# Expert tiles: gate and up computed with the weights stationary, from a ring of copied weights

### What does this kernel compute?

```python
def geglu(x, w1, w2, w3):
    return jax.nn.gelu(x @ w1, approximate=False) * (x @ w2) @ w3
xf = x.reshape(-1, C)                      # 2048 tokens, C = 128
shared = geglu(xf, w1s, w2s, w3s)          # inner width 512
idx = jnp.argmax(xf @ Wg, axis=-1)
final = jnp.zeros_like(xf)
for e in range(N_EXPERTS):                 # 8
    y = geglu(xf, W1[e], W2[e], W3[e])
    final = final + jnp.where((idx == e)[:, None], y, 0.0)
return (shared + final).reshape(B, T, C)
...
x = x + attn_a(layernorm(x))
x = x + ffn(layernorm(x))
x = x + attn_b(layernorm(x))
x = x + ffn(layernorm(x))
```

### Which lines change?

Gate and up are turned round: for each of four pieces of 128 inner columns the expert's weights are stationary and the tile's 128 tokens move, so their results lie with the inner index on the partitions. turn_hidden, hidden_columns and the tile ehT are gone, and down takes the hidden block as product leaves it, one tile back instead of two. ScalarE copies the 128x1024 gate and up weights of each tile's expert from w12 to a ring of four (wnow), two tiles ahead; it reads the expert from registers itself, and TensorE does so only in down. The first two copies stand among the gelus of the shared chunk 2.

```diff
+        def load_word(eng, s):
+
+            return eng.value_load(eword[0:1, bass.ds(s, 1)], min_val=0, max_val=NE ** 6 - 1)
+
+        def expert_of(word, j):
+
+            return (word // NE ** j) % NE
...
-        eg, eh, ehT, er = cut(2, CH), cut(2, CH), cut(2, CH), cut(SLOT_TILES, D)
+        eg, eh, wnow, er = cut(2, CH), cut(2, CH), cut(4, 2 * INTER), cut(SLOT_TILES, D)
...
-        e_hturn, e_hcol = per_layer("e_hturn", st, 2), per_layer("e_hcol", st, 2)
+        e_wgate = per_layer("e_wgate", st)
...
-                def gate(s, k, e):
+                def gate(s, k):
                     pe.wait_ge(e_col[f].sem, e_col[f].item(s))
                     pe.wait_ge(e_gelu[f].sem, e_gelu[f].spare(s, 2))
-                    nc.tensor.matmul(PS[:, k % 2], xrT[:, k], w12[:, e, 0:INTER],
-                                     start=True, stop=True).then_inc(e_gate[f].sem, 1)
-
-                def up(s, k, e):
+                    pe.wait_ge(e_wgate[f].sem, e_wgate[f].item(s))
+                    for j in range(KI):
+                        ins = nc.tensor.matmul(PS[:, k % 2, j * P:(j + 1) * P], wnow[:, k, j * P:(j + 1) * P], xrT[:, k],
+                                               start=True, stop=True)
+                    ins.then_inc(e_gate[f].sem, 1)
+
+                def up(s, k):
                     pe.wait_ge(e_hid[f].sem, e_hid[f].spare(s, 2))
-                    nc.tensor.matmul(PS[:, 2 + k % 2], xrT[:, k], w12[:, e, INTER:2 * INTER],
-                                     start=True, stop=True).then_inc(e_up[f].sem, 1)
-
-                def turn_hidden(s, k):
+                    for j in range(KI):
+                        ins = nc.tensor.matmul(PS[:, 2 + k % 2, j * P:(j + 1) * P],
+                                               wnow[:, k, INTER + j * P:INTER + (j + 1) * P], xrT[:, k],
+                                               start=True, stop=True)
+                    ins.then_inc(e_up[f].sem, 1)
+
+                def down(s, k, e):
                     pe.wait_ge(e_hid[f].sem, e_hid[f].item(s))
-                    pe.wait_ge(e_hcol[f].sem, e_hcol[f].spare(s, 2))
-                    for j in range(KI):
-                        ins = nc.tensor.transpose(PS[:, 4 + k % 2, j * P:(j + 1) * P],
-                                                  eh[:, k % 2, j * P:(j + 1) * P], ident)
-                    ins.then_inc(e_hturn[f].sem, 1)
-
-                def down(s, k, e):
-                    pe.wait_ge(e_hcol[f].sem, e_hcol[f].item(s))
                     pe.wait_ge(e_row[f].sem, e_row[f].spare(s, 1))
                     for j in range(KI):
-                        ins = nc.tensor.matmul(PS[:, 7, 0:P], ehT[:, k % 2, j * P:(j + 1) * P],
+                        ins = nc.tensor.matmul(PS[:, 7, 0:P], eh[:, k % 2, j * P:(j + 1) * P],
                                                w3t[:, e, j], start=(j == 0), stop=(j == KI - 1))
                     ins.then_inc(e_out[f].sem, 1)
-
-                def expert_of(word, j):
-
-                    return (word // NE ** j) % NE
 
                 def step(i, k, word, j0, s_min=None):
 
                         turn_in(s + 1, (k + 1) % 4)
                     enters = free_run or s_min < SLOT_TILES
                     if enters:
-                        gate(s, k % 4, expert_of(word, k - j0))
-                    if free_run or s_min >= 2:
-                        down(s - 2, (k - 2) % 4, expert_of(word, k - 2 - j0))
-                    if enters:
-                        up(s, k % 4, expert_of(word, k - j0))
-                    if free_run or 1 <= s_min < SLOT_TILES + 1:
-                        turn_hidden(s - 1, (k - 1) % 4)
-
...
-                    dve.wait_ge(e_hturn[f].sem, e_hturn[f].spare(s, 2))
+                    dve.wait_ge(e_out[f].sem, e_out[f].spare(s, 2))
...
-                    if s_min is None or s_min >= 2:
-                        out_rows(s - 2)
                     if s_min is None or s_min < SLOT_TILES:
                         product(s, k % 4)
+                    if s_min is None or s_min >= 1:
+                        out_rows(s - 1)
...
+                def place_weights(s, k, e):
+
+                    nc.scalar.copy(wnow[:, k, 0:2 * INTER], w12[:, e, 0:2 * INTER]).then_inc(e_wgate[f].sem, 1)
+
+                def shared_gelu(c, word=None):
                     for k in range(KI):
                         n = c * KI + k
                         act.wait_ge(f_gate[f].sem, f_gate[f].item(n))
                         act.wait_ge(f_hid[f].sem, f_hid[f].spare(n, 2))
                         nc.scalar.activation(gk[:, k % 2], PS[:, k % 2], ACT.Gelu).then_inc(f_gelu[f].sem, 1)
-
-                with act.Fori(0, NC - 1) as c:
+                        if word is not None and k % 2 == 0:
+                            place_weights(k // 2, k // 2, expert_of(word, k // 2))
+
+                with act.Fori(0, NC - 2) as c:
                     shared_gelu(c)
+                act.wait_ge(f_experts[f].sem, f_experts[f].item(0))
+                shared_gelu(NC - 2, load_word(act, 0))
 
                 def gelu(s, k):
                     act.wait_ge(e_gate[f].sem, e_gate[f].item(s))
                     act.wait_ge(e_hid[f].sem, e_hid[f].spare(s, 2))
                     nc.scalar.activation(eg[:, k % 2], PS[:, k % 2], ACT.Gelu).then_inc(e_gelu[f].sem, 1)
 
-                def hidden_columns(s, k):
-                    act.wait_ge(e_hturn[f].sem, e_hturn[f].item(s))
-                    act.wait_ge(e_out[f].sem, e_out[f].spare(s, 2))
-                    nc.scalar.copy(ehT[:, k % 2], PS[:, 4 + k % 2]).then_inc(e_hcol[f].sem, 1)
-
+                word = load_word(act, 0)
                 gelu(0, 0)
-                with act.Fori(0, (SLOT_TILES - 1) // 4) as i:
+                place_weights(2, 2, expert_of(word, 2))
+                with act.Fori(0, (SLOT_TILES - 3) // 4) as i:
+                    word = load_word(act, i * 4 + 1)
                     for k in range(1, 5):
                         gelu(i * 4 + k, k)
-                        hidden_columns(i * 4 + (k - 1), k - 1)
-                for s in range(1 + (SLOT_TILES - 1) // 4 * 4, SLOT_TILES + 1):
-                    if s < SLOT_TILES:
-                        gelu(s, s)
-                    hidden_columns(s - 1, s - 1)
+                        place_weights(i * 4 + (k + 2), (k + 2) % 4, expert_of(word, k + 1))
+                word = load_word(act, SLOT_TILES - 4)
+                for s in range(1 + (SLOT_TILES - 3) // 4 * 4, SLOT_TILES):
+                    gelu(s, s)
+                    if s + 2 < SLOT_TILES:
+                        place_weights(s + 2, (s + 2) % 4, expert_of(word, s + 2 - (SLOT_TILES - 4)))
                 shared_gelu(NC - 1)
 
             if last_phase >= 2:
```

More of the change, by code:

```diff
@@ L646, in step @@
                     if enters:
-                        gate(s, k % 4, expert_of(word, k - j0))
-                    if free_run or s_min >= 2:
-                        down(s - 2, (k - 2) % 4, expert_of(word, k - 2 - j0))
-                    if enters:
-                        up(s, k % 4, expert_of(word, k - j0))
-                    if free_run or 1 <= s_min < SLOT_TILES + 1:
-                        turn_hidden(s - 1, (k - 1) % 4)
-                def load_word(s):
-                    return pe.value_load(eword[0:1, bass.ds(s, 1)], min_val=0, max_val=NE ** 6 - 1)
+                        gate(s, k % 4)
+                        up(s, k % 4)
+                    if free_run or s_min >= 1:
+                        down(s - 1, (k - 1) % 4, expert_of(word, k - 1 - j0))
                 pe.wait_ge(f_experts[f].sem, f_experts[f].item(0))
-                word = load_word(0)
+                word = load_word(pe, 0)
                 for k in range(KI):
@@ L670, in ffn @@
                 with pe.Fori(0, (SLOT_TILES - 2) // 4) as i:
-                    word = load_word(i * 4)
+                    word = load_word(pe, i * 4)
                     for k in range(2, 6):
                         step(i, k, word, 0)
-                word = load_word(SLOT_TILES - 4)
-                for s in range(2 + (SLOT_TILES - 2) // 4 * 4, SLOT_TILES + 2):
+                word = load_word(pe, SLOT_TILES - 4)
+                for s in range(2 + (SLOT_TILES - 2) // 4 * 4, SLOT_TILES + 1):
                     step(0, s, word, SLOT_TILES - 4, s)
@@ L1309, in _ @@
             for sig in [a_qk, a_gate, a_y, s_exp, s_col, t_exp] + \
-                    [s[0] for s in (f_gelu, e_gelu, e_hcol)]:
+                    [s[0] for s in (f_gelu, e_gelu)]:
                 act.sem_inc(sig.sem, sig.start)
@@ L1365, in ffn @@
                 nc.scalar.copy(lgT, PS[:, 6]).then_inc(f_lgcols[f].sem, 1)
-                def shared_gelu(c):
+                def place_weights(s, k, e):
+                    nc.scalar.copy(wnow[:, k, 0:2 * INTER], w12[:, e, 0:2 * INTER]).then_inc(e_wgate[f].sem, 1)
+                def shared_gelu(c, word=None):
                     for k in range(KI):
@@ L1492, in _ @@
```

(2 more changed lines are left out.)

### What does the profiler show before the change?

The page is one execution under the profiler, slowest core; times in us unless marked ns, Lnnn a source line. Parts: engine busy times, 40 slices in busy tenths (PEclk is TensorE's granted clock), DMA queues, the critical chain, the costliest instruction groups (busy, mean ns, idle before and its releaser), DMA issues.

```text
span 611.8 us, 13465 instructions
## 1 busy us (share of the span) xinstructions
PE 537.3 (88%) x4010; PEld 354.4 (58%) x4011; DVE 388.2 (63%) x1017; ACT 333.7 (55%) x722; POOL 169.9 (28%) x231
## 2 busy tenths in 40 slices
PE   2999667997999987577999999999985997999987
PEld 1422144554666654366888777887864554666654
DVE  4699945752333327894999999999965651333334
ACT  6311057331333336784999999999977331333331
POOL 0377710071232230373021212122110063132330
PEclk9999967998999999895999999999998997999999
DMA  8970000013111008475744314412000013111104
GB/s 295 352 133 0 1 1 1 1 52 50 35 41 31 27 6 169 149 221 176 261 121 132 85 54 118 122 56 79 3 2 1 1 44 53 34 34 37 29 8 139
DMA packets 79500, 48.25 MB, mean 79 GB/s; under 512 B 11284, under 2 KB 75722, under 8 KB 79460
## 3 DMA queue, kind: packets, MB, share of 16 engines
q1 hardware_dynamic: 76968, 43.58, 25.5%
q0 software_dynamic: 2496, 4.22, 2.1%
HBM read 32.11 MB, written 16.58 MB: 80 GB/s over the span
## 4 chain that ended last, share of the span: by engine, by line
PE 63%; DVE 17%; issue 9%; ACT 8%; DMA 1%; POOL 1%; DVEq 0%; ACTq 0%; SPq 0%; POOLq 0%
PE PS L793 8%; PE PS L630 8%; PE PS L610 7%; PE PS L615 7%; PE PS L810 5%; PE PS L538 4%; PE PS L622 3%; ACT xn L1325 3%; DVE PS L939 3%; PE PS L545 3%; PE PS L750 3%; DVE arena L948 2%; PE PS L769 2%; PE PS L550 2%; PE PS L755 2%
## 5 line engine op out<-in xcount | busy, mean ns | idle before, releaser
L1447 ACT ACTIVATE xT<-PS,nmax 128x256 f32<-128x256 f32 x256 | 101.3, 489 | 12.6 <-DVE nmax L1229 11.6
L1522 POOL DMA_INDIRECT token_out<-arena,slot_ids x46 | 45.2, 982 | 129.2 <-DVE arena L1104 129.2
L1225 DVE TENSOR_REDUCE mxs<-PS 128x4 f32<-128x1024 f32 x64 | 78.4, 1224 | 2.2
L1454 ACT COPY arena<-PS 128x512 f32<-128x512 f32 x128 | 70.7, 626 | 0.6 <-PE PS L793 0.6
L793 PE MATMUL PS<-C,xT 128*128 128x128 f32 x512 | 69.9, 280 | 1.1 <-ACT arena L1454 0.9
L1385 ACT COPY arena<-PS 128x512 f32<-128x512 f32 x46 | 27.0, 586 | 79.6 <-PE PS L622 79.6
L630 PEld LDWEIGHTS PS<-w3t,arena 128*128 128x128 f32 x368 | 44.5, 191 | 34.6 <-issue 34.6
L1104 DVE COPY arena<-PS 128x128 f32 (+1 forms) x46 | 13.4, 292 | 79.8 <-PE PS L630 79.8
L793 PEld LDWEIGHTS PS<-C,xT 128*128 128x128 f32 x512 | 56.0, 143 | 6.1 <-ACT xT L1447 1.0
L630 PE MATMUL PS<-w3t,arena 128*128 x368 | 52.6, 286 | 3.2 <-ACT arena L1385 3.2
L1516 POOL DMA_INDIRECT slot_rows<-xn,slotu x32 | 31.1, 971 | 82.6 <-DVE slotu L1059 73.5
(11 more groups left out here) (153 smaller groups left out, 1002.1 us busy)
## 6 DMA issues: line engine op xcount, KB each, us to landing
arena<-query_parts SPq DMA_DIRECT2D x96, 128.0 KB
query_parts<-arena SPq DMA_DIRECT2D x12, 384.0 KB, 3.6
w<-w_dram SPq DMA_DIRECT2D x2, 2048.0 KB, 14.2
arena<-key_parts SPq DMA_DIRECT2D x24, 128.0 KB
slot_rows<-crow SPq DMA_DIRECT2D x2, 1483.5 KB, 11.9
arena<-slot_rows SPq DMA_DIRECT2D x46, 64.5 KB, 1.8
w3t<-w_dram SPq DMA_DIRECT2D x8, 256.0 KB, 5.9
arena<-token_out SPq DMA_DIRECT2D x8, 256.0 KB, 3.6
```

The lines of the kernel that those rows point to most:

```text
L1225: nc.vector.tensor_reduce(mxs[:, k % 2], main, AX_X, ALU.max).then_inc(s_max.sem, 1)
L1447: nc.scalar.activation(pr[:, k % 2, a], main[:, a], ACT.Exp, scale=SCALE, bias=nmax[:, (k // HG) % 2, h:h + 1]).then_inc(s_exp.sem, 1)
L1454: nc.scalar.copy(prT[:, k % 2, 2 * a:2 * a + 2].rearrange("p a t -> p (a t)"), PS[:, 5 + a])\
L1522: pool.indirect_dma_start(token_out[:, :], bass.IndirectOffsetOnAxis(ap=slot_ids[:, s:s + 1], axis=0), er[:, s], None, bounds_check=TOK - ...
```

### How fast was the old version?

| what | value |
|---|---|
| time, median of 3 | 616.01 us (614.9 to 616.83) |
| the profiled execution: its time, its span | 613.98 us, 611.8 us |
| TensorE busy, share of the span | 537.3 us, 88% |
| VectorE, ScalarE, GpSimd busy | 388.2, 333.7, 169.9 us |
| granted TensorE clock, 175 to 200 us and 535 to 570 us (tiles of the two layers) | 1.00 of full speed |
| ScalarE copy of the hidden block, 128x512, one of 46 | 586 ns |
| ScalarE gelu of a tile, 128x512, one of 46 | 597 ns |
| VectorE product of a tile, one of 46 | 688 ns |

### What happened to the run time?

New time over old: 0.958, so faster.

The changed kernel took 589.81 us (median of 4, 588.02 to 591.67) against 615.54 us before (median of 4): a ratio of 0.958, 95% interval 0.955 to 0.960, or 25.7 us less. The profiled spans are 585.9 and 611.8 us, 25.9 apart. The forecast of 598 us (591 to 607) had the direction right and the gain too small by 8.2 us.

A forecast was written before the change was run, and what follows sets the result against it. TensorE was taken to bound the expert tiles: a step falling from 3.34 to about 2.95 us, 46 tiles at 0.37 to 0.39 us giving about 17.5 us, plus 2 us from the drain; 598 us predicted, range 591 to 607.

The forecast's parts named there:

- the sum: Expert tiles on TensorE: new step of 0.11 + 0.92 + 0.92 + 0.95 = 2.90 us, about 2.95 with some issue.
- TensorE sets the pace: Expert tiles: one group of matmuls starts where the one before ends; the step was 3.34 us before the change.
- the gain reaches the end whole: Shared block behind the tiles and stores follow TensorE's end, so the gain arrives whole, less a microsecond or two.
- ScalarE's copy of the weights lies off the path: Expert tiles: 128x1024 copy at most 1.2 us, 1.8 us with gelu in a 2.9 us step, two tiles ahead.
- cutting gate and up in four pieces: Gate and up on TensorE: a weight load ahead of every pass makes each grow by 0.03 to 0.09 us.
- The step that failed: Price of a load-and-pass group on TensorE: seen as 0.95 us for down, 0.89 in the shared block; gate and up 0.92.
- TensorE would lose less time to issue: Expert step: about 0.1 us was issue or waiting; less expected, as only down still reckons an expert's address on TensorE.
- The drain: Pipeline's end drains one step earlier: down's 3.2 us of waits over both layers nearly all go; say 2 us.
- The way to slower: Weight loads not hidden behind 128-column matmuls: 0.14 us per load and pass, step 3.5 us, about 624 us; slower 0.06.

### Why was the prediction right in direction and its gain too small?

The main cause of the measured gain is that TensorE, which sets the pace of the 46 expert tiles, takes 2.82 us for a tile instead of 3.34. 46 times 0.515 us are 23.7 of the 25.7 us. Two things make it: the four transposes are gone from TensorE's queue (put back unused, they cost 17.8 us), and down no longer waits in line (moved back between gate and up in the changed kernel, it cost 12.1 us; moved behind both in the kernel before, with VectorE's order changed to match and all else kept, it brought 7.5 us). These runs do not add up to the gain, as each was taken in a different kernel. The split is read from the steps: the transposes took 0.43 us; down took 0.98 us on average with a gap of 0.09 us in front of it (four steps, 161.65 to 175.01 us of the kernel before, of which the sum's 0.95 was the shortest) and now takes 0.89 without one, 0.18 less; gate and up grew by 0.07 together, and 0.03 went to small delays elsewhere. Together that is 0.51 us.

Point by point:

- That TensorE sets the pace and the gain reaches the end whole: right. The two tile stages became 13.0 and 13.2 us shorter, the span 25.9 us.
- That ScalarE's copy of the weights lies off the path: right. It takes 1.04 us (1.2 us was given as the most), and no instruction waited for it.
- That cutting gate and up in four pieces costs 0.03 to 0.09 us each: right at the lower end. Gate went from 0.86 to 0.90 and up to 0.89 us; the sum used 0.92 for each, 0.05 us too much in a step.
- The step that failed is the price of a group of eight weight loads with their passes. The sum took down at 0.95 us, gate and up half way between that and the better figure, and left 0.05 us for issue. The kernel before held the better figure, 0.89 us for the same group in the shared expert's chunk behind the tiles, and the forecast named why it was shorter (its first load ran ahead) without asking what kept down's from doing so. It was down's place right behind a wait: with down moved behind both gate and up, and no work removed, its load ran ahead and it took 0.89 us. In one step of the kernel before, ScalarE's copy of the hidden block ended at 165.62 us, when gate had 0.1 us left to stream, and down's first load began at 165.89 us, with its matmul. That cost down 0.10 us there, and 0.17 us in front of it (0 to 0.17 over four steps). In the changed kernel down stands behind gate and up, its first load starts 0.11 us ahead of its matmul (157.07 and 157.18 us), and down takes 0.89 us. So the step is 2.82 us and not 2.95. Of these 0.13 us, down is 0.06, gate and up 0.05, and issue about 0.02; over 46 tiles they are 6 of the 8.2 us that the forecast missed.
- That TensorE would lose less time to issue because it reckons fewer experts' addresses: not borne out for gate and up. With both at a fixed expert the kernel before took 617.77 us against 614.48. Most of the 0.1 us in a step that the forecast ascribed to issue or waiting was the gap in front of down.
- The drain: 2 us were expected, as down's waits of 3.2 us for ScalarE's copy would nearly all go, and a microsecond or two to be lost again on the way. The number was close, but 1.3 us of waiting stayed, for VectorE's copy of the rows. The ends of the stages, filling and draining, gave 2.5 us, and nothing was lost.
- The way to slower, 0.14 us for a weight load with its pass: it did not come. Eight take 0.89 us, 0.111 each.

The Trainium skill says in TensorE: Matmul & The Clock Gate, section Architectural detail: the array is 16× 32×32, not 1× 128×128, that TensorE's queue can pull a weight load ahead of matmuls in flight. The traces agree, and show when it happened in this kernel: with down moved behind gate and up in the kernel before, its load started 0.43 us ahead of its matmul, and where down waited for ScalarE's copy it started 0.01 us ahead.

Of the 0.27 us from the end of ScalarE's copy to down's first load, the signal and the reckoning of down's own address behind the wait were not separated by a run. The trace shows a register operation of 0.10 us at down's line in that time; what down would take with its address ready before the wait is open.

### What carries over to other kernels?

Where one kind of group shows two prices in a trace, ask what keeps the dear one from the cheap one's price before putting either into a sum. Measure TensorE's groups from start to start: gaps of up to 0.17 us in front of down stood in a stage that showed TensorE busy for 25.00 of 25 us, as the ends of matmuls are modelled. A group whose input comes from another engine in the same step was best placed here behind all the work that does not need that input, so that its weights could be loaded ahead.

### What did the runs show that was not expected?

Down's placing alone, with no work removed, was worth 7.5 us (1.2%) in a stage where TensorE showed busy for 25.00 of 25 us; the forecast had no such term. And the same eight loads and passes took 0.89, 0.95 or 0.99 us at a granted clock of 0.99 to 1.00, and their time went with the start of the first load: 0.11 us or more ahead of the first matmul, 0.05 us (162.46 and 162.51 us in the kernel before), and 0.01 us or less.
